# Gated cross attention on one core: the second norm's rows turned through HBM and VectorE, and the layers of a step in another order

**Profiler page.** One profiled execution on the slowest core, in us unless ns is written; L12 is line 12 of the kernel. 1 busy time (PEld: TensorE's weight loads), 2 busy tenths in 40 slices (PEclk: granted clock), 3 DMA queues, 4 the chain that ended last, 5 costly groups with the idle time before them and its releaser, 6 DMA issues.

```text
span 269.4 us, 7912 instructions
## 1 busy us (share of the span) xinstructions
PE 261.6 (97%) x3124; PEld 214.4 (80%) x3124; DVE 218.4 (81%) x360; ACT 154.0 (57%) x351; POOL 102.7 (38%) x113
## 2 busy tenths in 40 slices
PE   7999998999999999999999999999999999988995
PEld 6788886888888888887888878888788888867885
DVE  2798998999829994799929997499956998799883
ACT  4566968845882559325791548816395256547400
POOL 3029621321680257311653227502473024413731
PEclk9999999999999999999999999999999999999999
DMA  6999880450496048351482334650444502240413
GB/s 218 387 319 306 181 214 22 116 123 15 159 310 148 0 158 253 120 97 58 157 276 75 56 141 154 211 112 5 156 139 138 117 3 77 80 80 9 149 40 119
DMA packets 57832, 37.04 MB, mean 138 GB/s; under 512 B 35921, under 2 KB 45393, under 8 KB 57809
## 3 DMA queue, kind: packets, MB, share of 16 engines
q1 hardware_dynamic: 57808, 36.73, 46.0%
HBM read 25.71 MB, written 11.01 MB: 136 GB/s over the span
## 4 chain that ended last, share of the span: by engine, by line
PE 48%; DVE 25%; ACT 11%; issue 10%; POOL 3%; DVEq 1%; ACTq 0%; POOLq 0%
PE acc L486 31%; ACT late L833 8%; PE acc L514 4%; DVE stats L988 3%; DVE spread L1136 3%; PE score_ps L621 2%; DVE turned L1089 2%; PE attn_ps L650 2%; PE attn_ps L514 2%; PE attn_ps L486 2%; DVE late L1173 2%; POOL shift L1345 2%; DVE x_parts L969 2%; DVE raw_spare L1011 2%; PE score_ps L662 1%
## 5 line engine op out<-in xcount | busy, mean ns | idle before, releaser
L486 PE MATMUL acc<-wf_parts,x_parts 128*128 128x512 f32 (+1 forms) x204 | 46.0, 379 | 0.2 <-DVE late L1165 0.2
L1338 POOL TENSOR_TENSOR rstd<-var_eps,minus_half 128x2 f32<-128x2 f32 (+1 forms) x19 | 15.1, 793 | 77.7 <-DVE var_eps L999 77.7
L486 PEld LDWEIGHTS acc<-wf_parts,x_parts 128*128 128x128 f32 x204 | 36.4, 188 | 7.7 <-ACT x_parts L731 0.9
L833 ACT ACTIVATE late<-attn_ps 32x256 f32<-32x256 f32 x108 | 40.5, 375 | 2.5
L486 PE MATMUL acc<-wv_parts,ctx_parts 128*128 128x512 f32 x144 | 34.9, 396 | 0.0
L486 PE MATMUL acc<-wk_parts,ctx_parts 128*128 128x512 f32 x144 | 34.8, 396 | 0.0
L805 ACT ACTIVATE k_keys<-k_t,bk_keys 128x64 f32<-128x64 f32 x112 | 27.6, 341 | 12.3 <-DVE k_t L1049 12.0
L486 PEld LDWEIGHTS acc<-wk_parts,ctx_parts 128*128 128x128 f32 x144 | 26.5, 188 | 6.0
L486 PEld LDWEIGHTS acc<-wv_parts,ctx_parts 128*128 128x128 f32 x144 | 26.5, 188 | 5.4
L486 PE MATMUL acc<-wq_parts,x_parts 128*128 128x512 f32 x120 | 28.5, 393 | 0.0
L486 PE MATMUL attn_ps<-wo_parts,xa_parts 128*128 128x512 f32 x120 | 28.0, 389 | 0.0
(11 more groups left out here) (123 smaller groups left out, 465.3 us busy)
## 6 DMA issues: line engine op xcount, KB each, us to landing
x_norm<-x SPq DMA_DIRECT2D x8, 512.0 KB, 5.5
v_scratch<-v_or_norm SPq DMA_DIRECT2D x8, 512.0 KB, 3.5
v_keys<-v_scratch SPq DMA_DIRECT2D x16, 256.0 KB, 3.7
x_res<-x SPq DMA_DIRECT2D x8, 512.0 KB, 3.4
ctx_raw<-ctx_t SPq DMA_DIRECT2D x7, 512.0 KB, 4.8
out<-late SPq DMA_DIRECT2D x13, 256.0 KB, 2.1
x_scratch<-raw_spare SPq DMA_DIRECT2D x5, 512.0 KB, 3.0
raw_spare<-x_scratch SPq DMA_DIRECT2D x20, 128.0 KB, 2.7
```

The source lines that it names most:

```text
L486: last = pe.matmul(dst, left(a, k), right(b, k), start=(n == 0), stop=(n == len(terms) - 1))
L833: nc.scalar.activation(attn_rows(g, q), attn_block(g, q), ACT.Identity).then_inc(a_out, 1)
L1338: nc.gpsimd.tensor_tensor(rstd[which][:, t], var_eps[which][:, t], minus_half[:, t], ALU.pow).then_inc(n_rstd[which], count)
```

**Old kernel.**

| | before |
|---|---|
| time, median of 3 runs | 272.91 us (271.83 to 273.38) |
| profiled execution: its own time, its span | 271.13 us, 269.4 us |
| busy: TensorE, its weight loads, VectorE, ScalarE, GpSimd | 97%, 80%, 81%, 57%, 38% |
| TensorE clock granted | full in all 40 slices |
| DMA queue, share of 16 engines | 46.0% |
| one loop step, 141.70 to 173.56 us: busy TensorE, VectorE, ScalarE, GpSimd | 31.81, 25.80, 17.98, 12.40 us of 31.86 |
| VectorE transpose of one chunk of x1 (L1011) in that step | 1.24 us |

**Computes.**

```python
def _L0_xattn_ref(q, k, v, Wq, bq, Wk, bk, Wv, bv, Wo, bo):   # H = 16, HD = 32
    Q = (q @ Wq.T + bq).reshape(bs, sl, H, HD)
    K = (k @ Wk.T + bk).reshape(bs, sl, H, HD)
    V = (v @ Wv.T + bv).reshape(bs, sl, H, HD)
    score = jnp.einsum('bshd,bsgd->bshg', Q, K)
    weight = jax.nn.softmax(score, axis=-1)
    attn = jnp.einsum('bshg,bsgd->bshd', weight, V).reshape(bs, sl, nf)
    return attn @ Wo.T + bo
...
x = x + jnp.tanh(g_xattn[0]) * _L0_xattn_ref(_layernorm(x), ctx_2048, ctx_2048, ...)
x = x + jnp.tanh(g_ffn[0]) * _L0_ffn_ref(_layernorm(x), ...)   # (x @ (W * scale).T) + bias
return x
```

**Modification.** The x2 of chunks 1 to 4 no longer goes through TensorE: ScalarE writes it scaled into x2_quads, SyncE stores it to HBM and loads it back in quarters, and VectorE transposes it into x2_t. From step 2 on V(i+1) stands ahead of Q(i+1), F is that of chunk i-2 in place of i-1, and O(i-1) stands at the end of the step, ahead of attention(i); O uses accumulator banks in place of the attention's. ScalarE copies attention(i) in part in the following step. Step 6 (K, Q, O, F, attention, V with the turning of x2(5)) and the last two steps are newly ordered, the chunk before the last three has its own x2 buffer, and the loop begins at step 3.

```diff
+        x2_extra = sb("x2_extra", [P, TILES, D])
+        x2_quads = wf_raw[:].rearrange("p k n -> p (k n)")
+        x2_t = x2_spare[:].rearrange("p t n -> p (t n)").rearrange("p (k n) -> p k n", k=KC)
+        x2_scratch = nc.dram_tensor("x2_scratch", (TOK, D), F32, kind="Internal").ap()
-            step(0)
-            step(1)
-            with engine.Fori(2, CHUNKS - ahead) as i:
+            for i in range(3):
+                step(i)
+            with engine.Fori(3, CHUNKS - ahead) as i:
                 step(i)
...
+        def x2_by_pe(c):
+            return isinstance(c, int) and not 1 <= c < CHUNKS - 3
+        def mid(c):
+            return not isinstance(c, int) or 3 <= c < CHUNKS - 1
...
             if layer == "v":
-                return ... else even[1]
+                return ... else even[0 if mid(c) else 1]
             if layer == "q":
-                return even[1 if second(c) else 0]
+                return even[1 if second(c) or mid(c) else 0]
             if layer == "o":
-                if o_in_attn(c):
-                    return attn_ps[:, BANK * t:BANK * (t + 1)]
-                return even[1 if isinstance(c, int) and c >= CHUNKS - 2 else 0]
+                return even[0 if isinstance(c, int) and c < 2 else 1]
...
+            def save_x2(c):
+                sp.wait_ge(n_done[1], TILES * (c + 1))
+                sp.sem_inc(sp_passed, 1)
+                sp.dma_start(x2_scratch.rearrange("(t p) n -> p t n", p=P),
+                             x2_quads.rearrange("p (t n) -> p t n", t=TILES)).then_inc(x2_saved, DMA)
+            def load_x2_quads(c):
+                sp.wait_ge(x2_saved, DMA * c)
+                sp.sem_inc(sp_passed, 1)
+                for q in range(QH):
+                    sp.dma_start(x2_quads[HD * q:HD * (q + 1)].rearrange("p (a x) -> p a x", x=P),
+                                 x2_scratch.rearrange("(a s) (q x) -> q s a x", s=HD, q=QH)[q]
+                                 ).then_inc(x2_moved, DMA)
...
             def sync_step(i):
...
+                if not second(i):
+                    load_res(i - 1)
                 if exists(i + 2):
                     load_ctx(i + 2)
+                if not second(i):
+                    save_x2(i - 2)
+                    load_x2_quads(i - 2)
+                if not late_f(i - 1):
+                    save_v(i + 1)
                 if exists(i + 2):
                     save_x(i + 2)
                 if exists(i + 3):
                     load_x(i + 3)
+                if not second(i) and not late_f(i - 1):
+                    save_y(i - 2, (0,))
                 if exists(i + 2):
                     load_x_quads(i + 2)
...
+                load_v(i + 1)
...
             def tensor_step(i):
...
                 if final(i):
                     o_layer(i - 1, "v", i, (0,))
                     late_f_tile(i - 2, 0)
                     o_layer(i - 1, "v", i, (1,))
-                    attend(i)
-                    turn_x2(i - 1, (0,))
-                    late_f_tile(i - 2, 1)
-                    return
+                    late_f_tile(i - 2, 1, lambda: turn_x2(i - 1, (0,)))
+                    return attend(i)
...
-                k_layer(i + 1)
-                o_layer(i - 1)
-                q_layer(i + 1, "f", i - 2)
-                attend(i)
-                if late_f(i - 1):
-                    v_layer(i + 1, tiles=(0,))
-                    turn_x2(i - 1)
-                    return v_layer(i + 1, tiles=(1,))
-                turn_x2(i - 1)
-                v_layer(i + 1)
-                f_layer(i - 1)
+                if late_f(i - 1):
+                    k_layer(i + 1, "o", prev_c=i - 2)
+                    q_layer(i + 1, "f", i - 3)
+                    o_layer(i - 1, "k", i + 1)
+                    f_layer(i - 2, "q", i + 1)
+                    attend(i)
+                    v_layer(i + 1, "o", (0,), i - 1)
+                    turn_x2(i - 1)
+                    return v_layer(i + 1, "o", (1,), i - 1)
+                if second(i):
+                    k_layer(i + 1)
+                    v_layer(i + 1, "f", prev_c=0)
+                    q_layer(i + 1, "k", i + 1)
+                    o_layer(i - 1, "v", i + 1)
+                    return attend(i)
+                k_layer(i + 1, "o", prev_c=i - 2)
+                v_layer(i + 1, "f", prev_c=i - 3)
+                q_layer(i + 1, "k", i + 1)
+                f_layer(i - 2, "v", i + 1)
+                o_layer(i - 1, "q", i + 1)
+                attend(i)
             def last_tensor_step(i):
                 late_f_tile(i - 2, 0)
                 o_layer(i - 1, "o", i - 2, (0,))
-                turn_x2(i - 2, (1,))
-                o_layer(i - 1, "o", i - 2, (1,))
+                o_layer(i - 1, "o", i - 2, (1,), lambda: turn_x2(i - 2, (1,)))
...
             def last_softmax_step(i):          # ScalarE
                 exp(i)
+                x2_apply(i - 1, 0)
                 spread_some(i)
-                x2_apply(i - 1, 0)
+                x2_high(i - 1, (0,))
                 last_attn_copy(i, 0)
-                x2_high(i - 1, (0,))
                 attn_high(i, 0)
-                x2_apply(i - 1, 1)
                 last_attn_copy(i, 1)
                 attn_high(i, 1)
+                x2_apply(i - 1, 1)
                 x2_high(i - 1, (1,))
             def scalar_step(i):
...
+                x2_apply(i - 2, 0)
+                x2_apply(i - 2, 1)
                 exp(i)
-                x1_high(i + 1)
+                if late_f(i - 1):
+                    x1_high(i + 1)
+                    attn_copy(i - 1, (1, 2, 3))
+                else:
+                    attn_copy(i - 1, (1,))
+                    x1_high(i + 1)
+                    attn_copy(i - 1, (2, 3))
+                attn_high(i - 1, 0)
+                attn_high(i - 1, 1)
+                x2_high(i - 2)
                 k_bias(i + 1)
...
+                x1_apply(i + 2)
+                ctx_high(i + 2)
+                attn_copy(i, (0,))
...
+            def x2_turn(c):
+                dve.wait_ge(x2_moved, DMA * QH * c)
+                nc.vector.transpose(x2_t.rearrange("p k (a s) -> p k a s", s=HD),
+                                    x2_quads.rearrange("p (a k r) -> p a k r", k=KC, r=HD)
+                                    ).then_inc(x2_turned, TILES)
...
             def last_softmax_step(i):          # VectorE
...
-                softmax_b(i)
                 o_residual(i - 1, 0)
                 second_stats(i - 1, 0)
+                softmax_b(i)
                 spread_first(i)
...
             def vector_step(i):
                 softmax_a(i)
                 x1_turn(i + 1)
                 softmax_b(i)
+                if late_f(i - 1):
+                    x1_low(i + 1)
                 k_turn(i + 1, 0)
                 k_turn(i + 1, 1)
+                if not late_f(i - 1):
+                    x1_low(i + 1)
+                    v_bias(i + 1, 0)
+                if not second(i):
+                    x2_turn(i - 2)
+                if not late_f(i - 1):
+                    v_bias(i + 1, 1)
+                    norm_stats(0, x_norm, i + 2)
+                if not second(i):
+                    attn_low(i - 1, 0)
+                    attn_low(i - 1, 1)
...
+                if not second(i):
+                    x2_low(i - 2)
+                spread_first(i)
                 q_turn(i + 1, 0)
                 q_turn(i + 1, 1)
                 q_pads(i + 1)
...
+                if not second(i):
+                    f_residual(i - 2, 0)
+                    f_residual(i - 2, 1)
+                o_residual(i - 1, 0)
+                o_residual(i - 1, 1)
+                second_stats(i - 1, 0, 1)
```

More of the change, by code:

```diff
@@ L300, in x2_source @@
         def x2_source(c):
-            return lambda t: by_k(x2_bank(c, t))
+            if x2_by_pe(c):
+                return lambda t: by_k(x2_bank(c, t))
+            return lambda t: x2_t[:, :, P * t:P * (t + 1)]
         def at_parts(c):
@@ L307, in x1_parts @@
         def x1_parts(c):
-            return xa_parts if isinstance(c, int) and c < FIRST_BOUNCED else x2_parts
+            return xa_parts if by_pe(c) else spare_parts
         def ctx_of(c):
@@ L319, in x2_of @@
         def x2_of(c):
-            return x2_spare if isinstance(c, int) and c == CHUNKS - 2 else x2
+            if isinstance(c, int) and c == CHUNKS - 2:
+                return x2_spare
+            return x2_extra if late_f(c) else x2
         def f_banks(c, t):
@@ L437, in _, with second_step @@
             load_x(3)
+            def second_step():
+                load_res(1)
+                load_ctx(3)
+                save_x(3)
+                load_x(4)
+                load_x_quads(3)
+                save_v(2)
+                save_y(0)
+                load_v(2)
             def sync_step(i):
@@ L441, in sync_step @@
                     return
-                if late_f(i - 2):
-                    save_y(i - 2, (0,))
```

(137 more changed lines are left out.)

51 lines of the change are left out of this document (26 added, 25 removed).

**Forecast.** TensorE was taken to bound the kernel, busy 31.81 us of a 31.86 us step. From 272.9 us, less 4.6 (transposes) and 0.8 (end), plus about 0.5 (waits in step 6), came 268.0 us, range 265.4 to 271.6.

**Outcome.** Slower: a run takes 1.0% more time than it did.

The changed kernel took 275.53 us (median of 4 runs, 274.37 to 278.73) beside 272.37 us before, 1.0101 times as long with a 95% interval of 1.0057 to 1.0145: about 1% slower, where 268.0 us was forecast. One of the four runs (278.73 us) fell into a slower state with a lower granted clock (0.98), and the ratio leaves it out. The profiled execution took 274.37 us, its span is 272.7 us, 3.3 us more than before.

The account below looks back on a forecast made before the run.

Parts of the forecast that it names:

- The saving: TensorE, chunks 1 to 4: without the turning of x2, 1.1 to 1.2 us a chunk go, about 4.6 us.
- All other matmuls stay and are only reordered: TensorE's queue: besides the removed turning of x2 nothing changes but the order, with no cost entered for it.
- A few microseconds of slack: x2's way through HBM: scale near 5 us, landing near 12, high part 14 to 16, F about 18 into the step.
- About 0.5 us for small waits in step 6: Step 6, where O comes early: new small waits add about 0.5 us.
- The end: Last chunk's attention had waited 1.65 us for the spread; a layer of F now stands there: 0.5 to 1 us back.
- The outcome on the other side: Bounce queues behind loads at the step's start, F waits over 2 us in four steps: 275.5 us; chance of slower 0.09.

**Why the prediction was wrong.**

The forecast was 268.0 us, faster; the kernel took 275.5 us, about 1% slower than before. The main cause: the new order was taken as free, and it is not. It puts attention directly ahead of score, and TensorE then stands still for want of instructions, 3.9 us over four steps, which eats most of the 4.7 us that the removed transposes give. Waits of 3.7 us in step 6 and 1.1 us in F make it a loss. Taking the gaps alone away did not win the time back, as x2's way through HBM then became the limit: it had no slack either.

- **The saving: right.** That 1.1 to 1.2 us a chunk of TensorE's time would go was read from the start of the transposes to the start of V, with V's small excess behind them. The four sets of transposes in the kernel before take 4.2 us, V's excess 0.5 us, and TensorE's busy time fell by 2.7 us (with modelled ends). Steps 2 to 6, less their waits, are about 5.5 us shorter.
- **"All other matmuls stay and are only reordered": the step that failed.** It put the new order at nothing, as long as the other engines deliver. But score right behind attention took 2.45 us too long at the loop's entry, and 0.6, 0.6 and 0.2 us at the three later scores. With attention put ahead of O in these steps, so that 24 long matmuls stand between, all four gaps were gone. With TensorE's loop written out, so that no branch stood there, they were 1.8 to 2.4 us each, and the kernel took 282.1 us; in each of them a block of TensorE's instructions was being moved. So the large gap comes from 512 short instructions in a row and not from the branch, and new code costs more than the loop's later rounds; whether the 0.55 us of those rounds are the branch's is not shown. With the new order kept and x2 turned on TensorE again the kernel took 277.1 us, 1.6% above the kernel before (0.7 to 2.4%): the order loses time without that way through HBM too, 1.3 us of it, in the profiled execution, on a K at a lower granted clock behind the first gap.

  The price was to be seen in the kernel before, in the one place where its score follows attention at once, step 1. Its timeline of TensorE:

```profile
42.78 1.50 PE L650 MATMUL attn_ps<-spread,v_keys 64*32 64x64 f32 x128
44.34 0.69 PE L621 MATMUL score_ps<-q_pad,k_keys 64*32 64x64 f32 x40
46.28 1.18 PE L621 MATMUL score_ps<-q_pad,k_keys 64*32 64x64 f32 x88 [1.25 <-issue]
```

  Score takes 3.05 us there to the next start, against 1.53 in every loop step. The change made four more such places, and four times 1.5 us would have been more than the whole saving; measured were 3.9 us.
- **"A few microseconds of slack" for x2's way through HBM: wrong.** The landing was put near 12 us into the step; in step 5 VectorE transposed x2 at 14.5 us (183.81 in a step from 169.29), behind a wait for the load. The prediction stopped at the high part of x2; F also needs the low part, which VectorE made 19.4 us into that step (188.66), behind 3.6 us of other work, where F stands at 18. There was no slack: F took 0.3 to 0.5 us too long in each loop step, and where the gaps were taken away F waited up to 1.4 us and the time stayed (276.2 us, and 274.8 with Q's transposes also moved ahead of the spread in step 6). O's residual waited for the store of the y before it, and x2's own store was issued behind loads of V, residual and context, 512 KB each. With y in a buffer of its own, so that only the first of these waits went, the time stayed where it was (275.3 us): x2's store then landed after 6.3 us in place of 3.9.
- **"About 0.5 us for small waits in step 6": under-sized seven times.** It was 3.7 us. VectorE has F's residual and the second norm's statistics of two chunks in this step now, where it had those of one, and is busy 31.1 of its 35.3 us. With Q's transposes ahead of the spread 1.2 us of the step went, half of it came back behind the next score, and the time stayed (275.3 us).
- **The end: right.** 0.5 to 1 us were forecast, 0.78 came.
- **The outcome on the other side.** The prediction said that the kernel would take 275.5 us if F waited over 2 us in each of four steps. The number came, by luck: F lost 1.1 us in all, and the rest came from elsewhere.

What stays open: no run has the new order with neither the gaps nor the way through HBM, so what the rest of the order costs alone is not shown. And 0.9 us more than before lie ahead of step 2, where TensorE's order is unchanged; in the profiled executions of the experiments it is 0.6 us or more, against a single execution of the kernel before. The trace of the changed kernel has two waits there that the kernel before has not, 0.48 us in the first V for VectorE and 0.28 us ahead of the first score for ScalarE; why they came was not tried.

**What to carry to other kernels.**

A stretch of TensorE's queue costs its matmuls only as long as its instructions arrive: count instructions per microsecond as well as columns, and keep long matmuls between two stretches of short ones. Look in the profile for the one place where the planned neighbours already meet; an "issue" gap there is a first price for every place that the change adds (here 1.5 us a place, where 0.2 to 2.5 us came). When work leaves the busy engine, trace the ring that it joins: here F, store, residual, x2's way through HBM and F again take a whole step with little to spare, so the freed time turned into waits.

**What the runs showed of the hardware.**

- TensorE starved in straight code: where 256 short matmuls with 256 weight loads (3 us of work) stood in a row, a gap of 1.8 to 2.4 us came 52 to 58 matmuls into the second half, with a block of TensorE's instructions moving in that stretch. With 24 long matmuls between the halves the same block cost nothing. The loop's second and third rounds showed 0.55 us instead, with no block.
- Such a gap can cost twice. Behind gaps of 2.06, 2.14 and 2.40 us the granted clock was at 0.63, 0.52 and 0.84 of full speed over the next 3.7, 2.5 and 6.6 us, and K took 7.00, 6.84 and 6.72 us in place of 5.74; behind others of 1.81 and 1.99 us, and of 2.05 us in a run that differs only in VectorE's order in step 6, it stayed full. At full speed the array runs at 2.4 GHz, and 1.2 GHz is the other level.
- A 512 KB store of the same form landed after 3.0 us (median of the stores of x1; in the loop's steps nothing was issued in the 6 us before them). It took 3.9 and 6.3 us (medians) behind loads of V, residual and context, 512 KB each, the longer one where it was issued 0.5 us behind the last of them.
